# x, x1 and the result kept channel by token: 32x32 transposes on VectorE, the output and the weighted values transposed, the key bias replicated

## Chip, cores and metric

One core of one Trainium2 chip runs the kernel. The metric is device microseconds of one execution.

## The reference

x is a float32 tensor (8, 16, 16, 256): eight images of 256 tokens with 256 channels. Two blocks follow, each with a group norm in front (32 groups of 8 channels) and a residual around it.

```python
x = x + _L0_conv_ref(_gn(x), w_qkv0, w_out0, w_qkv1, w_out1)   # linear attention, 16 heads, along columns and along rows
x = x + _L1_conv_ref(_gn(x), Wq, bq, Wk, bk, Wv, bv, Wo, bo, sigma)
# L1: r_qk = q.k - gw * dist(w) within a row, c_qk the same within a column; softmax of each;
#     out = r_attn @ v + c_attn @ v;  return out @ Wo.T + bo
```

L0 has no softmax: dots = q k^T / 16 and out = dots v, so q (k^T v) is the same. x1 is the sum after the first block, y the sum after the second.

## The kernel before

`build` (from line 43) writes the five engines' programs by hand, with semaphores. One image is a batch of 256 tokens. The loop runs as a software pipeline: in `batch(b)` TensorE makes the queries' products of batch b (`queries`, L1021), the scores of batch b-1, the keys and values of b+1 (`project_kv`), the output projection of b (`project_out`, L1039), q of b+1 (`project_q`), the weights' transposes and weighted values of b-1, the key-value products of b+1 (`key_value`, L1003) and t and the values of b (`project_t`, `project_values`). Batch 0 is written out, batches 1 to 6 are a hardware loop, and the last batch has an end of its own. Most float32 products are split into a high and a low float32r part and done in three passes (`product`, L924; all its matmuls are recorded at L930); in the opening and the end some are plain float32 (L1179, L1193, L1255, L1298).

Layout before. x is loaded twice per batch, tokens on partitions, 1 KB per packet: `x_in` (L212) two batches ahead for the norm, `x_res` (L216) for the residual. TensorE transposes `x_in` into channels on partitions (`transpose_x`, L1129, matmuls at L937), VectorE takes the norm's statistics from PSUM (`moments_of`, L580; `statistics`, L588). `project_out` has the tokens of o as stationary operand, so its result in `y_bank` stands token by channel; VectorE adds `x_res` to it (L734), which gives `x1`; TensorE transposes `x1` too (L1156), and VectorE takes the statistics of that. Then, for both norms together: `group_mean` (L941), `spread` (L598), `group_variance` (L946), `variance` (L610), the inverse root on GpSimd (L306), `coefficients` (L615), and ScalarE's `normalise` (L367) from PSUM. `weighted_values` (L1091) gives tokens on partitions, VectorE adds `x1b` = x1 + bias (GpSimd, L333) in `final_sum` (L687), SP stores `y_out`, 256 KB in packets of 1 KB (L221).

What sets the order around the change. Each engine runs its list in order. VectorE's list of a batch (L711) begins with `split_x` (xn_hi, xn_lo), `low_t` (t_lo, which the scores wait for) and `low_values`, and goes on with four transposes of o (L645), the logits, `split_o`, the reciprocal of the softmax sums (L696), the x1 add, the statistics. GpSimd's list is `turn` (xt_lo L297, xt_hi L300), `weights` (L336), the inverse root and x1b. SP's list is `place_v`: 16 copies from k_v into v_wide, 32 KB each (L246), which `key_value` waits for, 8 per axis, the first 8 when two kv tiles are taken by ScalarE, the others when four are; then the two loads and the store.

The opening is in plain order: loads on both DMA queues, among them the key bias `bk` in 4-byte pieces into a column of `wk_in` (L228); `group_variance(0)` waits for it together with wq and wk, since `fold_g` (L1192) multiplies both; then the first keys and values (`first_kv`), the transposes of wo, q (`first_q`), transposes of x of batch 1, `key_value(0, ...)`. In the end (from L855 and L1248) the steps of batch 7 are split finer, and the result `y_last` is added and stored in two halves (L919, L280).

## Time and profile before

| | us |
|---|---|
| median of 3 runs | 236.09 (235.19 to 236.96) |
| the profiled execution | 236.2 |
| its span, first to last instruction | 234.0 |

The profile is of one execution. A busy time is that of an engine's instructions; the idle time in front of an instruction is put down to what ended last before it. Matmuls are pipelined, so one starts before the former has ended, and the step between two starts is the cost of one. The granted clock is a share of TensorE's full 2.4 GHz.

### The profile page before, as it was taken

How to read it: one execution, taken by the hardware profiler on the slowest of the kernel's cores; microseconds unless marked ns; L12 is line 12 of the kernel's file. 1: busy time of each engine (PE TensorE's matmuls, PEld its weight loads, DVE VectorE, ACT ScalarE, POOL GpSimd, SP SyncE). 2: the span in 40 equal slices, each digit the busy share in tenths (PEclk: the TensorE clock that was granted, in tenths of full speed). 3: DMA queues.
4: the chain of work that ended last, by engine and by line, in shares of the span. 5: the costliest groups of instructions: out<-in, count | busy, mean ns of one | idle time of the engine just before them, and what ended most of it. 6: DMA issues, size and time to landing. Idle time of an engine off the chain costs nothing.

```text
span 234.0 us, 7886 instructions
## 1 busy us (share of the span) xinstructions
PE 211.2 (90%) x3194; PEld 184.9 (79%) x3194; DVE 164.2 (70%) x447; ACT 111.4 (48%) x260; POOL 68.2 (29%) x96
## 2 busy tenths in 40 slices
PE   7199967899899999999999999999999999969984
PEld 7165745788788988898889888997899799958872
DVE  5187449756984599459945994599458946786673
ACT  2064243517373656366545745484539362923441
POOL 6040016004604153414441354126411732012100
PEclk9769999999999999999999999999999999999999
DMA  6962300023002410231023202230123112110002
GB/s 204 334 157 43 65 31 3 20 51 115 4 14 51 119 48 4 51 103 67 0 50 71 103 0 45 50 117 12 39 51 99 35 35 52 49 50 0 0 0 90
DMA packets 16397, 14.22 MB, mean 61 GB/s; under 512 B 3712, under 2 KB 15872, under 8 KB 16384
## 3 DMA queue, kind: packets, MB, share of 16 engines
q1 hardware_dynamic: 15120, 12.40, 20.2%
q10 hardware_dynamic: 1264, 1.64, 2.2%
q8 instruction: 9, 0.15, 0.3%
q14 instruction: 4, 0.03, 0.0%
HBM read 7.74 MB, written 2.10 MB: 42 GB/s over the span
## 4 chain that ended last, share of the span: by engine, by line
PE 57%; DVE 14%; issue 12%; DMA 5%; POOL 3%; ACT 2%; SPq 2%; ACTq 1%; DVEq 1%; POOLq 0%
PE bank L930 20%; PE tiled L930 12%; PE tiled L994 7%; PE tiled L1017 6%; DVE kv L637 5%; DMA wk_in<-in_L_conv_bk_dram 4%; PE tiled L1034 2%; DVE t_lo L701 2%; DVE x L734 2%; PE bank L937 2%; DMA v_wide<-k_v 1%; PE bank L1179 1%; SPq L246 1%; DVE y_out L691 1%; POOL xt_lo L297 1%
## 5 line engine op out<-in xcount | busy, mean ns | idle before, releaser
L406 ACT ACTIVATE o_hi<-o_turned 128x256 fp32r<-128x256 f32 x30 | 12.9, 523 | 33.0 <-DVE o_turned L645 33.0
L306 POOL TENSOR_TENSOR rstd<-var_eps,minus_half 128x4 f32<-128x4 f32 (+1 forms) x10 | 9.3, 929 | 65.8 <-DVE var_eps L613 65.8
L387 ACT ACTIVATE q<-tiled 128x512 f32<-128x512 f32 x16 | 9.6, 597 | 34.9 <-PE tiled L994 32.6
L394 ACT ACTIVATE kv<-tiled,head_scale 128x512 f32<-128x512 f32 x32 | 19.4, 694 | 5.3 <-PE tiled L1017 4.8
L333 POOL TENSOR_TENSOR x1b<-x,bias_out 128x256 f32<-128x256 f32 x14 | 12.5, 909 | 32.0 <-DVE y_out L691 32.0
L645 DVE STREAM_TRANSPOSE o_turned<-tiled 128x512 f32<-128x512 f32 x32 | 20.1, 679 | 0.6 <-PE tiled L1034 0.6
L637 DVE TENSOR_TENSOR kv<-tiled,block_mask 128x1024 f32<-128x1024 f32 x16 | 18.8, 1219 | 2.3 <-PE tiled L1017 2.3
L1034 PE MATMUL tiled<-kv,q 64*32 64x128 f32 x1024 | 16.7, 272 | 3.2 <-issue 1.4
L374 ACT ACTIVATE xn<-bank,nbias,rstd 128x256 f32<-128x256 f32 x30 | 14.6, 564 | 8.6 <-DVE nbias L618 8.6
L297 POOL TENSOR_TENSOR xt_lo<-xn,xn_hi 128x256 fp32r<-128x256 f32 x14 | 16.2, 1180 | 7.6 <-DVE xn_hi L622 7.6
L1034 PEld LDWEIGHTS tiled<-kv,q 64*32 64x32 f32 x1024 | 14.3, 105 | 5.0 <-issue 4.1
L930 PE MATMUL tiled<-wout_hi,o_hi 128*128 128x256 f32 x60 | 17.0, 283 | 1.3 <-DVE o_lo L664 1.3
L1017 PE MATMUL tiled<-v_wide,k_v 64*32 64x128 f32 x1024 | 16.8, 272 | 1.4 <-DMA v_wide<-k_v 0.9
L383 ACT ACTIVATE k_v<-bank 128x512 f32<-128x512 f32 x24 | 13.8, 603 | 8.0 <-PE bank L930 4.2
L930 PE MATMUL tiled<-wout_hi,o_lo 128*128 128x256 f32 x60 | 16.9, 281 | 0.0
L1017 PEld LDWEIGHTS tiled<-v_wide,k_v 64*32 64x32 f32 x1024 | 14.2, 105 | 3.3 <-issue 2.5
L930 PE MATMUL tiled<-wout_lo,o_hi 128*128 128x256 f32 x60 | 16.8, 281 | 0.0
L339 POOL TENSOR_TENSOR attn<-exp_col,inv_sum 128x512 f32<-128x512 f32 x6 | 6.3, 1042 | 34.6 <-DVE inv_sum L696 34.6
L585 DVE BATCH_NORM_STATS2 moments<-bank 128x6 f32<-128x256 f32 x32 | 12.2, 421 | 4.7 <-PE bank L937 2.8
L734 DVE TENSOR_TENSOR x<-tiled,x_res 128x512 f32<-128x512 f32 x7 | 4.8, 691 | 13.3 <-PE tiled L930 13.3
L664 DVE TENSOR_TENSOR o_lo<-o_turned,o_hi 128x256 fp32r<-128x256 f32 x30 | 13.8, 505 | 0.0
L930 PEld LDWEIGHTS tiled<-wout_hi,o_hi 128*128 128x128 f32 x60 | 11.3, 189 | 2.5 <-DVE o_lo L664 1.0
(274 smaller groups left out, 652.9 us busy)
## 6 DMA issues: line engine op xcount, KB each, us to landing
v_wide<-k_v SPq DMA_DIRECT2D x122, 32.0 KB, 2.0
x_res<-in_x_dram SPq DMA_DIRECT2D x8, 256.0 KB, 3.2
x_in<-in_x_dram SPq DMA_DIRECT2D x8, 256.0 KB, 3.3
out_dram<-y_out SPq DMA_DIRECT2D x7, 256.0 KB, 2.2
wqkv_in<-in_L_conv_w_qkv_dram SPq DMA_DIRECT2D x2, 384.0 KB, 6.5
wqkv_in<-in_L_conv_w_qkv_dram ACTq DMA_DIRECT2D x2, 384.0 KB, 7.6
wout_in<-in_L_conv_w_out_dram SPq DMA_DIRECT2D x8, 64.0 KB, 3.9
wl<-in_L_conv_Wq_dram SPq DMA_DIRECT2D x1, 256.0 KB, 3.5
```

The costliest lines, as they stand in the source:

```text
L297: pool.tensor_tensor(xt_lo[:, c, :].rearrange("p (w h) -> p w h", w=SIDE), by_axis(xn[0][:, c, :], 0), by_axis(xn_hi[0][:, c, :].bitcast(F ...
L374: last = act.activation(xn[k][:, c, :], norm_bank[k][:, c * TOKENS:(c + 1) * TOKENS], ACT.Identity, bias=nbias[:, k, c:c + 1], scale=rstd[ ...
L383: act.activation(k_v[:, axis, t, :, :].rearrange("p i d -> p (i d)"), src[:, :], ACT.Copy).then_inc(kv_taken, 1)
L394: last = act.activation(kv[:, 1, :, :, :, :, head // 2, own].rearrange("p x t c s e -> p (x t c s) e"), tiled[:, 1, :, :].rearrange("p x n ...
L406: last = act.activation(by_axis(o_hi[:, axis, p, :], axis), flipped(axis, p), ACT.Copy)
L637: last = dve.tensor_tensor(kv[:, 0, :, :, :, :, pair, :].rearrange("p x t c s e -> p (x t c s) e"), tiled[:, 0, :, :].rearrange("p x n -> ...
L645: dve.transpose(o_turned[:, axis, t * QUADS:(t + 1) * QUADS, 0:2 * FOUR], tiled[:, axis, t, :].rearrange("p (g k) -> p g k", k=2 * FOUR)). ...
L664: last = dve.tensor_tensor(by_axis(o_lo[:, axis, p, :], axis), flipped(axis, p), by_axis(o_hi[:, axis, p, :].bitcast(FP32), axis), ALU.sub ...
L930: last = pe.matmul(dst, a, b, start=(first and i == 0), stop=(final and i == len(passes) - 1))
L994: last = pe.matmul(q_bank[i][:, m * TOKENS:(m + 1) * TOKENS], w[:, axis, c, m * P:(m + 1) * P], xs[:, c, :], start=(n % 6 == 0), stop=(n % ...
L1017: last = pe.matmul(tiled[pair * PAIR:(pair + 1) * PAIR, r, axis, first:first + P], k_v[rows, axis, t, 0, channels], v_wide[rows, axis, t, ...
L1034: last = pe.matmul(tiled[j * QUAD:(j + 1) * QUAD, axis, t, quad * P:(quad + 1) * P], q[rows, axis, c, tokens], kv[rows, quad // 2, axis, t ...
```

## The change

x is loaded once per batch (`load_x`), in four DMAs that each put blocks of 32 tokens by 32 channels on 32 partitions, 128 bytes to a piece, into `x_blocks`. VectorE transposes the 32x32 blocks (`flip_x`), after which x stands channel by token in `x_new`; `res[0]` and `res[1]` keep it for the residual, GpSimd copying res[1] to res[0] and x_new to res[1] once per batch. `project_out` and `weighted_values` exchange stationary and moving operand, so that x1 and the weighted values come out channel by token; the count and size of their matmuls stay. TensorE's transposes of x and x1 are gone, statistics and `normalise` read SBUF. The result is added in `y_turned`, flipped by VectorE one batch later (`flip_y`) and stored in four DMAs in pieces of 128 bytes. xn_lo moves from VectorE to GpSimd. `bk` is loaded after the other biases, replicated by VectorE (`bk_rep`) and multiplied with wq in two matmuls of their own (`fold_columns`), and `fold_g` has 256 columns instead of 257. `bias_out` gets a column form, `bias_col`, which GpSimd adds to x1 a batch later (`add_bias`). In the end the output projection of the last batch is finished one half of the channels at a time, in two banks, and x1 is transposed back by TensorE for the last sum.

```diff
+            def blocks_of(ap, b):
+
+                return ap[bass.ds(b, 1), :, :].rearrange("z (t l) (c g a) -> g l c (z t) a", l=QUAD, c=CC, a=QUAD)
+
             def load_x(b):
-                sp.dma_start(x_in[:, :, :], x_dram[bass.ds(b, 1), :, :].rearrange("a (t p) d -> p (a t) d", p=P)
-                             ).then_inc(x_loaded, 16)
...
+                for g in range(QUADS):
+                    sp.dma_start(x_blocks[g * QUAD:(g + 1) * QUAD, :, :, :], blocks_of(x_dram, b)[g]).then_inc(blocks_loaded, 16)
...
             def store_y(b):
-                sp.wait_ge(out_ready, b + 1)
...
+                sp.wait_ge(y_flipped, b + 2)
+                for g in range(QUADS):
+                    sp.dma_start(blocks_of(out_dram, b)[g], y_out[g * QUAD:(g + 1) * QUAD, :, :, :]).then_inc(stored, 16)
...
+            sp.dma_start(wk_in[:, :, DIM], bk.rearrange("(c p) -> p c", p=P), allow_slow_non_contiguous=True).then_inc(bias_loaded, 16)
             sp.dma_start(sig[:, :], sigma.rearrange("(a n) -> a n", a=1).partition_broadcast(P)).then_inc(bias_loaded, 16)
-            load_residual(0)
+            load_x(0)
...
+                if has_two:
+                    store_y(b - 2)
                 if x_ahead:
-                    sp.wait_ge(xt_ready[0], b + 3)
-                    load_x(LAST if x_ahead == AGAIN else b + 3)
-                next_residual(b + 1)
-                if has_prev:
-                    store_y(b - 1)
-
-            next_x(1)
+                    next_x(b + 3, LAST if x_ahead == AGAIN else b + 3)
...
+            store_y(LAST - 2)
             store_y(LAST - 1)
...
+                pool.tensor_tensor(xn_lo[0][:, :, :], xn[0][:, :, :], xn_hi[0][:, :, :].bitcast(FP32), ALU.subtract).then_inc(xn_split[0], 1)
...
                 if has_prev:
+                    add_bias(b - 1)
                     weights(b - 1)
...
+                pool.wait_ge(x_flipped, b + 3)
+                pool.wait_ge(x1_ready, b + 1)
+                pool.tensor_tensor(move_gate[:, :], minus_half[:, 0, 0:1], minus_half[:, 0, 0:1], ALU.add)
+                pool.tensor_copy(res[0][:, :, :], res[1][:, :, :]).then_inc(x_moved, 1)
+                pool.wait_ge(x_moved, 2 * b + 1)
+                pool.tensor_tensor(move_gate[:, :], minus_half[:, 0, 0:1], minus_half[:, 0, 0:1], ALU.add)
+                pool.tensor_copy(res[1][:, :, :], x_new[:, :, :]).then_inc(x_moved, 1)
...
+            normalise(0, 1)
             mask_kv(0)
-            normalise(0, 1)
...
+            def flip_x(b, dst):
+
+                dve.wait_ge(blocks_loaded, STORE * (b + 1))
+                if dst is x_new and not (isinstance(b, int) and b == 2):
+                    dve.wait_ge(x_moved, 2 * (b - 2))
+                dve.transpose(dst[:, :, :].rearrange("p c n -> p (c n)"), x_blocks[:, :, :, :].rearrange("p c g a -> p (c g a)")
+                              ).then_inc(x_flipped, 1)
...
+            def flip_y(b):
+
+                dve.wait_ge(out_ready, b + 2)
+                dve.wait_ge(stored, STORE * (b + 2))
+                dve.transpose(y_out[:, :, :, :].rearrange("p c g a -> p (c g a)"), y_turned[:, :, :].rearrange("p c n -> p (c n)")
+                              ).then_inc(y_flipped, 1)
...
-                dve.wait_ge(xn_hi_done[0], b)
-                dve.tensor_tensor(xn_lo[0][:, :, :], xn[0][:, :, :], xn_hi[0][:, :, :].bitcast(FP32), ALU.subtract).then_inc(xn_split[0], 1)
...
                 if has_prev:
+                    flip_y(b - 2)
+                flip_x(b + 2, x_new)
+                if has_prev:
                     invert_sums(b - 1)
                 else:
                     make_mask(2)
+                dve.wait_ge(x_flipped, b + 3)
+                moments_of(0, [x_new[:, c, :] for c in range(CC)])
                 dve.wait_ge(y_ready, b + 1)
-                dve.wait_ge(res_loaded, 16 * (b + 1))
                 dve.wait_ge(x1b_ready, b)
-                dve.tensor_tensor(x1[:, :, :].rearrange("p t d -> p (t d)"), y_bank[:, :],
-                                  x_res[:, :, :].rearrange("p t d -> p (t d)"), ALU.add).then_inc(x1_ready, 1)
-                moments_of(0, b + 2)
-                statistics(b + 2, BOTH, moments_of(1, b))
+                if has_prev:
+                    dve.wait_ge(x_moved, 2 * b)
+                dve.tensor_tensor(x1[:, :, :].rearrange("p c n -> p (c n)"), y_bank[:, :],
+                                  res[0][:, :, :].rearrange("p c n -> p (c n)"), ALU.add).then_inc(x1_ready, 1)
+                dve.wait_ge(x1_ready, b + 1)
+                statistics(b + 2, BOTH, moments_of(1, [x1[:, c, :] for c in range(CC)]))
...
+            flip_x(0, res[0])
             low_qkv(1)
...
+            flip_y(LAST - 2)
             dve.wait_ge(x1b_ready, LAST)
-            for t, done in ((0, x1_half), (1, x1_ready)):
-                dve.tensor_tensor(x1[:, t, :], y_bank[:, t * DIM:(t + 1) * DIM], x_res[:, t, :], ALU.add).then_inc(done, 1)
-            statistics(LAST + 2, ONLY_X1, moments_of(1, LAST, last_x_bank))
+            dve.wait_ge(x_moved, 2 * LAST)
+            for c, done in ((0, x1_half), (1, x1_ready)):
+                dve.wait_ge(y_ready, LAST + c + 1)
+                dve.tensor_tensor(x1[:, c, :], last_y_bank[c][:, 0:TOKENS], res[0][:, c, :], ALU.add).then_inc(done, 1)
+                dve.wait_ge(done, 1 if c == 0 else BATCHES)
+                last = dve.bn_stats(moments[:, 1, c, :], x1[:, c, :])
+            statistics(LAST + 2, ONLY_X1, last)
...
+            flip_y(LAST - 1)
             dve.wait_ge(x1b_ready, BATCHES)
...
+                for m in range(CC):
+                    cols = slice(m * P, (m + 1) * P)
+                    last = product(y_bank[:, m * TOKENS:(m + 1) * TOKENS],
+                                   [((wout_hi[:, axis, p, cols], wout_lo[:, axis, p, cols]),
+                                     (o_hi[:, axis, p, :], o_lo[:, axis, p, :])) for p in range(CC)],
+                                   first=(axis == 1 and m == 0), final=(axis == 0 and m == CC - 1))
...
-                pe.wait_ge(kv_taken, TILES * (b + 1) + TT)
-                transpose_x(b + 2)
-                project_q(b + 1, 0, range(0, 3))
-                pe.wait_ge(x1_ready, b + 1)
-                pe.wait_ge(kv_taken, TILES * (b + 1) + TT + 1)
-                transpose_tokens(x1, norm_bank[1]).then_inc(xt_ready[1], 1)
-                project_q(b + 1, 0, range(3, 12))
+                project_q(b + 1, 0)
                 if has_prev:
                     transpose_weights(b - 1)
+                pe.wait_ge(kv_taken, TILES * (b + 1) + 1)
...
                 if has_prev:
-                    weighted_values(b - 1, 0)
-                    weighted_values(b - 1, 1)
+                    weighted_values(b - 1)
...
-            pe.wait_ge(qk_loaded, 3 * 16)
+            pe.wait_ge(qk_loaded, 2 * 16)
...
+            for m in range(CC):
+                for c in range(CC):
+                    last = pe.matmul(last_y_bank[m][:, 0:TOKENS], wout_in[:, 0, c, m * P:(m + 1) * P], o_last[:, c, :],
+                                     start=False, stop=(c == CC - 1))
+                last.then_inc(y_ready, 1)
+            keep_busy(6)
+            group_mean(LAST + 2, ONLY_X1)
```

On TensorE the piece of a loop batch behind the output projection (L930, in the changed file L978) stands as follows before: products of q (L994) between the transposes of x_in and of x1 (L937).

```order
L1151 ISA
L1130 ISA
L937 MATMUL bank<-ident,x_in 128x128 x4
L994 MATMUL tiled<-xn_hi,wqkv_hi 128x256
L994 MATMUL tiled<-xn_lo,wqkv_hi 128x256
L994 MATMUL tiled<-xn_hi,wqkv_lo 128x256
L1155 REGISTER_ALU
L937 MATMUL bank<-ident,x 128x128 x4
```

The same place now, where the three rows of q ahead of L1135 are the last of twelve that follow the output projection's last product directly; L1135 are the transposes of the weights, L991 is the group mean.

```order
L1042 MATMUL tiled<-xn_hi,wqkv_hi 128x256
L1042 MATMUL tiled<-xn_lo,wqkv_hi 128x256
L1042 MATMUL tiled<-xn_hi,wqkv_lo 128x256
L1135 MATMUL bank<-ident,attn 128x128 x4
L1205 ISA
L990 ISA
L991 MATMUL bank<-mv,group_avg 128x4
```

Both groups of transposes are gone, and nothing stands between the output projection and the weights' transposes but q. On VectorE, in the loop, the piece between the low part of the output (o_lo) and the end of the statistics reads before:

```order
L679 TENSOR_REDUCE neg_max<-log_row 128x2
L680 TENSOR_REDUCE neg_max<-log_col 128x2
L664 TENSOR_TENSOR o_lo<-o_turned,o_hi 128x16x16 x2
L696 RECIPROCAL inv_sum<-exp_sum 128x4
L732 REGISTER_ALU
L734 TENSOR_TENSOR x<-tiled,x_res 128x512
L583 REGISTER_ALU
L585 BN_STATS moments<-bank 128x6 x4
L591 ISA
L592 MEMSET gate 128x1
L595 BN_AGGR mv<-moments 128x2 x4
```

and now, with L608 the flip of the result, L601 that of x, and the statistics of x (x_new) and of x1 apart:

```order
L707 TENSOR_REDUCE neg_max<-log_col 128x2
L691 TENSOR_TENSOR o_lo<-o_turned,o_hi 128x16x16 x2
L607 REGISTER_ALU
L608 STREAM_TRANSPOSE y_out<-y_turned 128x512
L598 ISA
L601 STREAM_TRANSPOSE x_new<-x_blocks 128x512
L722 RECIPROCAL inv_sum<-exp_sum 128x4
L614 BN_STATS moments<-x_new 128x6 x2
L762 REGISTER_ALU
L766 TENSOR_TENSOR x<-tiled,res 128x512
L614 BN_STATS moments<-x 128x6 x2
L620 ISA
```

The flips stand ahead of the reciprocal, and the statistics of x ahead of the x1 add. In the opening VectorE goes from the first normalised x (L813, then its turned copy) to the low weights before:

```order
L618 SCALAR_TENSOR_TENSOR nbias<-gmean,rstd 128x2
L813 TENSOR_SCALAR xn<-tiled,rstd,nbias 128x256
L818 COPY attn<-xn 128x256 x2
L752 SCALAR_TENSOR_TENSOR wqkv_lo<-wqkv_in,wqkv_hi 128x2x256
L754 TENSOR_TENSOR wqkv_lo<-wqkv_in,wqkv_hi 128x2x512
```

and now, where L601 is the flip of batch 0's x:

```order
L647 SCALAR_TENSOR_TENSOR nbias<-gmean,rstd 128x2
L850 TENSOR_SCALAR xn<-tiled,rstd,nbias 128x256
L855 COPY attn<-xn 128x256 x2
L601 STREAM_TRANSPOSE res<-x_blocks 128x512
L784 SCALAR_TENSOR_TENSOR wqkv_lo<-wqkv_in,wqkv_hi 128x2x256
L786 TENSOR_TENSOR wqkv_lo<-wqkv_in,wqkv_hi 128x2x512
```

The flip, which waits for the block load, has come between them.

## Rows read from the trace of the kernel before

**Rows 1.** One steady batch: us; busy PE, PEld, DVE, ACT, POOL; granted clock, DMA share, GB/s.

```profile
130.00:154.00 24.00, 23.44 (x394) 21.42 (x394) 17.93 (x47) 12.94 (x33) 8.74 (x11) 1.00 0.21 55
```

**Rows 2.** Chain of waits, two batches of the loop: start us, us, what.

```profile
121.04 0.70 DVE x L734
...
145.01 0.70 DVE x L734
```

**Rows 3.** Waits of TensorE from 105 to 200 us (four batches): total, times, longest.

```profile
PE bank L930 <- DVE t_lo L701: 1.3, 4, 0.4
```

**Rows 4.** Timeline of TensorE, one batch: start us, us, instruction, [idle before <-releaser].

```profile
144.65 0.60 PE L937 MATMUL bank<-ident,x_in 128*128 128x128 f32 x4
...
146.24 0.36 PE L994 MATMUL tiled<-xn_hi,wqkv_hi 128*128 128x256 f32 x1
...
147.40 0.60 PE L1087 MATMUL bank<-ident,attn 128*128 128x128 f32 x4
147.83 0.31 PE L943 MATMUL bank<-mv,group_avg 128*128 128x4 f32 x2
...
151.26 2.03 PE L1017 MATMUL tiled<-v_wide,k_v 64*32 64x128 f32 x128
```

**Rows 5.** Timeline of VectorE, the same batch.

```profile
142.97 0.18 DVE L696 RECIPROCAL inv_sum<-exp_sum 128x4 f32<-128x4 f32 x1 [1.12 <-ACT exp_col L413]
145.01 0.69 DVE L734 TENSOR_TENSOR x<-tiled,x_res 128x512 f32<-128x512 f32 x1 [1.86 <-PE tiled L930]
...
146.52 0.76 DVE L585 BATCH_NORM_STATS2 moments<-bank 128x6 f32<-128x256 f32 x2 [0.15 <-PE bank L937]
```

**Rows 6.** Groups by line, the whole span: xcount | busy us, mean ns | idle before.

```profile
L645 DVE STREAM_TRANSPOSE o_turned<-tiled 128x512 f32<-128x512 f32 x32 | 20.1, 679 | 0.6 <-PE tiled L1034 0.6
...
L333 POOL TENSOR_TENSOR x1b<-x,bias_out 128x256 f32<-128x256 f32 x14 | 12.5, 909 | 32.0 <-DVE y_out L691 32.0
...
L339 POOL TENSOR_TENSOR attn<-exp_col,inv_sum 128x512 f32<-128x512 f32 x6 | 6.3, 1042 | 34.6 <-DVE inv_sum L696 34.6
```

**Rows 7.** SP's queue, the same batch, its last copy alone, and the copies' landing.

```profile
140.03 10.26 SPq L246 DMA_DIRECT2D v_wide<-k_v  x16
...
149.70 0.59 SPq L246 DMA_DIRECT2D v_wide<-k_v  x1
...
DMA to landing us min/median/max: 1.9/2.0/3.5
```

**Rows 8.** The opening: chain, SP, landing of the residual (last number), VectorE, TensorE.

```profile
2.63 8.52 DMA wk_in<-in_L_conv_bk_dram
...
5.90 1.83 SPq L216 DMA_DIRECT2D x_res<-in_x_dram  x1
...
x_res<-in_x_dram SPq DMA_DIRECT2D x1, 256.0 KB, 8.0
...
15.23 0.69 DVE L752 SCALAR_TENSOR_TENSOR wqkv_lo<-wqkv_in,wqkv_hi 128x512 fp32r<-128x512 f32 x1
...
22.11 0.60 PE L1104 MATMUL bank<-ident,wl 128*128 128x128 f32 x4
```

**Rows 9.** Windows of the opening, and the DMA packets of the second.

```profile
6.00:7.00 1.00, 0.28 (x2) 0.09 (x1) 0.90 (x5) 0.00 (x0) 0.00 (x0) 1.00 1.03 372
10.00:11.00 1.00, 0.00 (x0) 0.00 (x0) 0.00 (x0) 0.00 (x0) 0.00 (x0) 0.50 1.01 236
...
DMA packets 736, 0.24 MB, mean 236 GB/s; under 512 B 508, under 2 KB 736, under 8 KB 736
```

**Rows 10.** The end: VectorE's last sum, and SP's last two stores.

```profile
231.46 0.42 DVE L919 TENSOR_TENSOR q<-tiled,k_v 128x256 f32<-128x256 f32 x1 [1.33 <-PE tiled L1318]
...
230.16 2.10 SPq L280 DMA_DIRECT2D out_dram<-q  x2
```

**Rows 11.** VectorE's two xn_lo lines: duration ns min/median/max.

```profile
L624 DVE TENSOR_TENSOR xn_lo<-xn,xn_hi x7: 691/1107/1108, 37.0 to 180.6; 128x512 fp32r<-128x512 f32 x7
...
L631 DVE TENSOR_TENSOR xn_lo<-xn,xn_hi x7: 691/693/694, 56.0 to 200.6; 128x512 fp32r<-128x512 f32 x7
```

192 lines of the change are left out of this document (95 added, 97 removed).

## The prediction

> **What bounds the kernel now.** I read the busy time of one steady batch first. In 24.00 us TensorE is busy for 23.44 at a granted clock of 1.00, VectorE for 17.93, GpSimd for 8.74 [rows 1]; so a batch costs what TensorE issues in it plus its few waits. The chain of waits then gives the period: the add that makes x1 recurs every 145.01 - 121.04 = 23.97 us, and six such batches run in the loop [rows 2]. TensorE's own waits are few; the longest group is 1.3 us in four batches, 0.32 us each, for t_lo [rows 3]. Next the piece of TensorE's timeline that the change rewrites [rows 4], VectorE beside it [rows 5], and the queue that feeds the next stage: SP issues 16 copies of v_wide in 10.26 us, the last at 149.70, and a copy lands 2.0 us after its issue [rows 7], at 151.70. The second half of the key-value products, which needs it, starts about half of 2.03 us after 151.26 [rows 4], at 152.25. Half a microsecond of slack is all that there is: SP is a second bound right behind TensorE.
>
> **The loop.** The change takes eight 128x128 transposes per batch off TensorE. The stretch from the first of them (144.65) to the group mean (147.83) is 3.18 us [rows 4]. What stays in it is 12 products and four transposes of the weights. The last nine products take 147.40 - 146.24 = 1.16 us, 0.13 each, so 12 take 1.55 us; the four transposes take 147.83 - 147.40 = 0.43 us. That is 1.98 us of work, 1.2 less. But the mean waits for the statistics of x1, and that chain is shorter only by the trip through TensorE: the add starts at 145.01 and takes 0.69 us; today the second pair of statistics starts at 146.52 and the mean follows 1.31 us later [rows 4, 5]. Without the transposes the pair starts at about 145.75, the mean at 147.06. So this stretch gains 0.77 us, and 2.41 - 1.98 = 0.43 us of what the transposes leave free is a new wait of TensorE in front of the mean.
>
> The wait for t_lo goes as well. VectorE no longer makes xn_lo (1.11 us in most batches [rows 11]) ahead of t_lo, so t_lo comes 1.1 us earlier and 0.32 us of waiting [rows 3] ends. TensorE alone would thus gain 1.09 us a batch.
>
> SP takes part of it back. Its 16 copies begin when the second kv tile is taken, which moves earlier with TensorE by those 0.32 us (0.4 at most, as ScalarE is ahead of it), and has 0.5 us of slack; less some 0.1 for the semaphore, it allows 0.75. The smaller number counts.
>
> What is added lies beside this. Two VectorE transposes of 128x512: from SBUF none is in the trace; the ones from PSUM took 0.68 us [rows 6]. Bounds 0.68 and 1.11, the slowest VectorE op of that size on SBUF [rows 11]; taken 0.68, as it is the same operation. They stand ahead of the reciprocal, where VectorE is idle for 1.12 us until the exponentials are done [rows 5], and it arrives there 1.1 us earlier, so 1.36 us fits; without that cover the price would be up to 0.3 us on the weights. GpSimd gets xn_lo, and two copies of 128x512 behind the weights: 1.04 us each by its nearest row, with an upper bound of 2 x 0.91 = 1.82 by the bias add, and 0 below [rows 6]. It loses the bias add from the front of the batch, so xt_lo and xt_hi finish no later than now. The copies end near 147.8, ahead of the variance; queued behind them is the inverse root, whose readers have some 1 us to spare.
>
> A cost remains there. VectorE's xn_lo with two SBUF inputs takes 0.69 us alone and 1.11 beside GpSimd's x1b [rows 11]; the small statistics ops with two SBUF inputs now run beside GpSimd's copies. I count 0.1 us (bounds 0 and 0.4). The Trainium skill (SBUF — State Buffer, section "SBUF: two separate sides") says that VectorE and GpSimd share one port pair by an exclusive lock, the loser waiting for the whole instruction. By that rule the shift would wait for the second copy's end and the upper bound holds; the row shows only 0.42 us of delay for one instruction.
>
> Per batch: 0.75 - 0.1 = 0.65 us (range -0.2 to 1.09). Six loop batches: -3.9 us.
>
> **Small packets.** x is now fetched once per batch and in pieces of 128 bytes, four DMAs of 512 packets, and the result is stored in the same way. No such packet is in the trace. 1 KB packets: 372 GB/s at a busy share of 1.03 is 44 ns each on one of 16 engines. The second from 10 to 11 us moves 508 packets under 512 B and 228 others at a share of 1.01: (16.2 - 228 x 0.044) / 508 = 12 ns [rows 9]. So 128 B lies between 12 and 44 ns, or above if a short store is worse; in bytes it is nearest to the short row, and I take p = 16 ns. A load or store is then 128 x 16 ns = 2.0 us of all engines. In the loop both are issued behind the copies of v_wide, and have from 150.5 to 163.7 us, when the next copies start: 13.2 us for 256 packets per engine, free up to 52 ns.
>
> The Trainium skill (DMA: Bandwidth & Descriptors, "Specifications") says that transfers under 512 bytes miss line rate, since the engine reads, modifies and writes. That speaks against the change; no run here shows it. By that rule p is at the 1 KB packet's price or above it, which is the second or third rival below.
>
> **The opening.** The bias load, 8.52 us on the chain [rows 8], no longer holds up the group variance, and TensorE's first projections come several us earlier. But VectorE now has the first flip of x in front of the low weights, and that waits for the block load. Its predecessor, the residual, landed 5.90 + 8.0 = 13.9 us [rows 8]; with 2048 packets at 16 ns behind the same queue I put the landing at 15.2 and the end of the flip at 15.9, against 15.23 for the low weights now [rows 8]. So VectorE's chain starts 0.7 us later than now, though without its later waits: the low g ends at 20.1 and the transposes of wo start at 20.2 and not 22.11 [rows 8]. TensorE has then stood for almost 4 us; from 10 to 11 us, where it also stands, the granted clock is 0.50 (1.2 GHz) [rows 9], and I count 1.9 us for the products that follow at that clock, which uses the gain up (an estimate, between 0 and the whole 3.9 us of transposes and first q products, if all ran at half rate). The two products of the key bias add 1.1 us; x of batch 1 normalised ahead of the mask takes ScalarE 1.0 us but spares the later wait for xn_lo; the flips of batch 0 come about 0.8 us earlier. At the first output projection I count -0.8 us (bounds -2.5 and +4.4, the latter with p = 57 ns). Batch 0 keeps that, since SP bounds its end.
>
> **The end.** The statistics of the last x1 come 0.7 us earlier by the mechanism of the loop. Then it turns: the flip of batch 6's result stands ahead of the last two sums, and its store, four DMAs of 0.43 to 0.6 us, stands in SP's queue ahead of the last two stores. Those now end in issue at 230.16 + 2.10 [rows 10], the second behind the sum at 231.46 [rows 10]; the flip ends near 229.3, four issues at 231.4, so the last store starts at 232.0, 0.1 later than now, and lands behind 2.0 us of small packets. I count +0.5 us (bounds -0.4 and +4.2).
>
> **Sum.** -3.9 - 0.8 + 0.5 = -4.2 us against the profiled execution's own time, 236.2 us (span 234.0), which lies 0.1 above the median of the three runs, 236.09. 236.2 - 4.2 = 232.0 us. With p above 16 ns the opening grows by 0.128 us per ns. The end is 229.4 + 0.128 p for the store, 1.5 for the packets and the landing of the last two behind it, less 234.0: 0.128 p - 3.1 us, once that exceeds 0.5. The loop holds to 52 ns.
>
> **Rivals.**
> Packets of 28 to 47 ns: the flip of x waits in the opening and the last store in the end. At p = 44 that is +2.8 and +2.5 against -3.9: 236.2 + 1.4 = 237.6 us, no measurable change. For it: the 1 KB row; against it: the 12 ns.
> Packets so slow that they bound the kernel: with p from 48 ns the sum is above +2.4 us, and above 52 ns the copies of v_wide also queue behind the block transfers on SP's queue. At 57 ns the loop's two transfers need 14.6 us of 13.2, so each batch loses 1.4 and gains 0.65: 6 x 0.75 = +4.5, opening +4.4, end +4.2: 249 us, slower. For it: SP has half a microsecond of slack; against it: the short row.
> TensorE sets the pace, since SP's copies follow it more closely or land earlier, and the opening's load is early: -6.5 - 1.5 + 0 = 228.2 us.
> The transposes go but the lock takes their place: the small ops wait for both copies, 0.3 us a batch remain: -1.8 - 0.8 + 0.5, 234.1 us, no measurable change. For it: 0.42 us in one row; against it: the variance has slack.
>
> **How the numbers follow.** Forecast 0.43, the pace of TensorE 0.11, packets of 28 to 47 ns 0.22, the lock 0.06, slow packets 0.18. A measurement of this kernel tells about 1% (2.4 us) from no change: faster 0.54, same 0.28, slower 0.18. The range goes from the 228.2 of the third rival to 239.5, just into the second, and leaves out about 0.18.
>
> **What would show it.** Right: the period of the x1 add near 23.3 us; TensorE idle 0.4 us ahead of the group mean and a little in the second half of the key-value products, put down to v_wide; no wait for t_lo; the first flip on VectorE waiting for blocks until about 15 us; block loads landing in 3 to 4 us. Wrong: a flip of x or a copy of v_wide in the loop that waits for a block transfer; the statistics ops stretched to a microsecond; the mean still near 147.8 in its batch; the last stores landing 3 us later than their issue.

## The result, and the profile after

The changed kernel takes 228.46 us (median of 4 runs, 228.11 to 230.52) against 235.64 us for the kernel before (4 runs); the ratio is 0.971, with a 95% interval of 0.963 to 0.980. The forecast was 232.0. Its profiled execution took 228.57 us with a span of 226.8, where the kernel before had 234.0: 7.2 us less, and 4.2 had been summed. So the first thing to do is to find where the missing 3.0 us stand.

The x1 add on VectorE marks every batch, as before [rows 2]. VectorE's timeline after the change (start us, us, instruction, idle before and its releaser):

```profile
46.00 0.69 DVE L766 TENSOR_TENSOR x<-tiled,res 128x512 f32<-128x512 f32 x1 [1.72 <-PE tiled L978]
69.62 0.69 DVE L766 TENSOR_TENSOR x<-tiled,res 128x512 f32<-128x512 f32 x1 [1.06 <-PE tiled L978]
92.92 0.69 DVE L766 TENSOR_TENSOR x<-tiled,res 128x512 f32<-128x512 f32 x1 [1.05 <-PE tiled L978]
115.92 0.69 DVE L766 TENSOR_TENSOR x<-tiled,res 128x512 f32<-128x512 f32 x1 [1.06 <-PE tiled L978]
138.94 0.69 DVE L766 TENSOR_TENSOR x<-tiled,res 128x512 f32<-128x512 f32 x1 [1.06 <-PE tiled L978]
```

The same add of the kernel before:

```profile
47.84 0.69 DVE L734 TENSOR_TENSOR x<-tiled,x_res 128x512 f32<-128x512 f32 x1 [2.18 <-PE tiled L930]
73.11 0.69 DVE L734 TENSOR_TENSOR x<-tiled,x_res 128x512 f32<-128x512 f32 x1 [1.84 <-PE tiled L930]
97.08 0.69 DVE L734 TENSOR_TENSOR x<-tiled,x_res 128x512 f32<-128x512 f32 x1 [1.86 <-PE tiled L930]
```

The opening, up to the first add, gives 1.84 us (0.8 were forecast). The first period shrinks from 25.27 to 23.62, by 1.65; the second from 23.97 to 23.30; the steady one from 23.97 to 23.02, by 0.95 (0.65 were forecast for each). At the queries of the last batch TensorE is 8.56 us ahead of the kernel before (195.61 against 204.17), and 1.4 of these are lost again at the end; counted from the end of the sixth period (8.01 ahead) it is 0.8, where 0.5 were forecast. So of the missing 3.0 us the opening has 1.0, the first period 1.0 and the steady ones 1.3, less 0.3 at the end.

One steady batch on TensorE, after the change. First a window over it (us; busy PE, PEld, DVE, ACT, POOL; granted clock, DMA share, GB/s), then the timeline:

```profile
115.92:138.94 23.02, 22.78 (x386) 20.55 (x385) 18.48 (x48) 13.18 (x31) 10.69 (x16) 1.00 0.26 46
```

```profile
115.72 0.29 PE L1042 MATMUL tiled<-xn_hi,wqkv_hi 128*128 128x256 f32 x1
...
117.17 0.60 PE L1135 MATMUL bank<-ident,attn 128*128 128x128 f32 x4
117.87 0.39 PE L991 MATMUL bank<-mv,group_avg 128*128 128x4 f32 x2
...
121.38 2.44 PE L1065 MATMUL tiled<-v_wide,k_v 64*32 64x128 f32 x128
...
126.79 2.03 PE L1082 MATMUL tiled<-kv,q 64*32 64x128 f32 x128
128.75 0.39 PE L978 MATMUL bank<-xn_hi,t_hi 128*128 128x256 f32 x1
```

The queries and the first score product in the kernel before:

```profile
132.29 2.03 PE L1034 MATMUL tiled<-kv,q 64*32 64x128 f32 x128
134.65 0.39 PE L930 MATMUL bank<-xn_hi,t_hi 128*128 128x256 f32 x1 [0.32 <-DVE t_lo L701]
```

Read start against start with [rows 4]. From the first q product to the group mean it is now 2.15 us, where it was 3.18: 1.03 gained, of which the weights' transposes leave 0.27 as a wait (0.70 to the mean, where it was 0.43). The key-value products take 2.44 instead of 2.03: 0.41 lost inside them, 0.40 from start to start. From the queries to the first score product it is 1.96 us, where the wait for t_lo made it 2.36 (132.29 to 134.65): 0.40 gained. Less 0.08 for the mean itself, this is 1.03 - 0.40 + 0.40 - 0.08 = 0.95, the change of the period.

SP's queue in the same stretch, and in the next:

```profile
110.88 10.27 SPq L256 DMA_DIRECT2D v_wide<-k_v  x16
121.36 2.99 SPq L232 DMA_DIRECT2D out_dram<-y_out  x4
124.60 2.96 SPq L227 DMA_DIRECT2D x_blocks<-in_x_dram  x4
133.89 10.28 SPq L256 DMA_DIRECT2D v_wide<-k_v  x16
```

The sixteenth copy is issued at 120.6 and lands 2.0 later, at 122.6; in the chain of waits the second half of the key-value products starts at 122.67. SP is done with store and load at 127.6, six microseconds ahead of the next copies, so the small packets take nothing from the loop.

Of the runs below, the profiled executions of e5 and e9 were disturbed: their periods come from stretches at a granted clock of 1.00, and their spans and x1 columns carry no argument.

### The profile page after: what moved, and what is told of

Same layout as the page of the kernel before. It is cut to its first block, busy times and chain, and to the rows that moved or that the text cites. A ratio compares the mean times of both kernels' runs of the same rounds, so it can differ in the third digit from the quotient of the medians.

```text
span 226.8 us, 7872 instructions
## 1 busy us (share of the span) xinstructions
PE 206.8 (91%) x3132; PEld 180.2 (79%) x3132; DVE 172.4 (76%) x464; ACT 113.5 (50%) x259; POOL 80.7 (36%) x129
## 4 chain that ended last, share of the span: by engine, by line
PE 54%; SPq 17%; DVE 11%; issue 9%; DMA 4%; ACT 3%; POOL 1%; POOLq 0%; DVEq 0%
PE bank L978 23%; SPq L256 12%; PE tiled L978 8%; PE tiled L1082 6%; PE tiled L1065 5%; PE bank L1106 3%; PE tiled L1042 3%; DMA v_wide<-k_v 3%; SPq L227 2%; DMA x_blocks<-in_x_dram 1%; DVE x L766 1%; PE bank L1111 1%; DVE moments L614 1%; ACT kv L409 1%; DVE wqkv_lo L786 1%
## 5 line engine op out<-in xcount | busy, mean ns | idle before, releaser
L302 POOL TENSOR_TENSOR xn_lo<-xn,xn_hi 128x512 fp32r<-128x512 f32 x7 | 9.0, 1279 | 39.9 <-DVE xn_hi L651 39.9
L1065 PE MATMUL tiled<-v_wide,k_v 64*32 64x128 f32 x1024 | 18.4, 273 | 2.1 <-ACT q L402 0.9
L978 PE MATMUL tiled<-o_hi,wout_hi 128*128 128x256 f32 x60 | 17.2, 286 | 1.9 <-DVE o_lo L691 1.9
L978 PE MATMUL tiled<-o_hi,wout_lo 128*128 128x256 f32 x60 | 17.2, 286 | 0.0
L978 PE MATMUL tiled<-o_lo,wout_hi 128*128 128x256 f32 x60 | 17.1, 286 | 0.0
L691 DVE TENSOR_TENSOR o_lo<-o_turned,o_hi 128x256 fp32r<-128x256 f32 x30 | 16.2, 586 | 0.0
L978 PEld LDWEIGHTS tiled<-o_hi,wout_hi 128*128 128x128 f32 x60 | 11.5, 191 | 2.8 <-DVE o_lo L691 2.1
L978 PEld LDWEIGHTS tiled<-o_lo,wout_hi 128*128 128x128 f32 x60 | 11.5, 191 | 0.6
L978 PE MATMUL bank<-wqkv_hi,xn_hi 128*128 128x512 f32 x28 | 11.7, 416 | 0.0
L978 PEld LDWEIGHTS tiled<-o_hi,wout_lo 128*128 128x128 f32 x60 | 11.5, 192 | 0.0
```

What stands on the lines that cost most here:

```text
L691: last = dve.tensor_tensor(by_axis(o_lo[:, axis, p, :], axis), flipped(axis, p), by_axis(o_hi[:, axis, p, :].bitcast(FP32), axis), ALU.sub ...
L978: last = pe.matmul(dst, a, b, start=(first and i == 0), stop=(final and i == len(passes) - 1))
L1065: last = pe.matmul(tiled[pair * PAIR:(pair + 1) * PAIR, r, axis, first:first + P], k_v[rows, axis, t, 0, channels], v_wide[rows, axis, t, ...
```

## The experiments

All of them start from the changed kernel, unless said. Every time is the median of its runs, the ratio is to the kernel before in the same comparison; x1 is the start of the first x1 add, the period lies between the fourth and the fifth.

| run | us | ratio (95%) | span | x1 | period |
|---|---|---|---|---|---|
| before | 235.64 | 1 | 234.0 | 47.84 | 23.97 |
| changed | 228.46 | 0.971 (0.963 to 0.980) | 226.8 | 46.00 | 23.02 |
| e1_last_stores | 227.76 | 0.958 (0.950 to 0.966) | 226.4 | 46.26 | 23.01 |
| e2_split_copies | 224.96 | 0.951 (0.943 to 0.959) | 222.6 | 45.81 | 22.63 |
| e3_xnlo_vector | 230.35 | 0.974 (0.968 to 0.980) | 229.0 | 46.48 | 23.25 |
| e4_bias_early | 230.59 | 0.977 (0.972 to 0.982) | 228.0 | 47.04 | 23.03 |
| e5_flip_behind | 227.26 | 0.958 (0.951 to 0.965) | 228.9 | 46.02 | 23.04 |
| e6_transposes_back | 235.95 | 0.997 (0.992 to 1.001) | 234.6 | 45.11 | 24.04 |
| e7_load_twice | 229.20 | 0.969 (0.964 to 0.975) | 227.8 | 46.27 | 23.04 |
| e8_copies_twice | 228.91 | 0.972 (0.965 to 0.979) | 226.0 | 44.45 | 23.27 |
| e9_true_transposes | 229.66 | 0.962 (0.955 to 0.969) | 228.7 | 48.32 | 23.11 |
| e10_before_split (from before) | 237.05 | 1.001 (0.997 to 1.004) | 234.2 | 48.34 | 23.97 |
| c1_four_edits | 222.05 | 0.938 (0.933 to 0.942) | 220.6 | 42.72 | 22.62 |
| c2_early_flip | 222.17 | 0.940 (0.937 to 0.943) | 221.3 | 44.32 | 22.61 |

The period repeats within 0.03 us between runs whose loops are alike, the first x1 add only within 2 us (44.45 to 46.48 where nothing in the opening was touched), so the loop is read from periods and the opening with care.

### SP's copies: e2_split_copies and e10_before_split

```diff
-                place_v(b + 1, 0)
+                place_v(b + 1, 0, range(SEQS - 4))
...
                 take_kv(b + 1, 3)
+                act.wait_ge(kv_taken, TILES * (b + 2))
+                for s in range(SEQS - 4, SEQS):
+                    tokens = slice(s * SIDE, (s + 1) * SIDE)
+                    act.dma_start(v_wide[tokens, 0, :, s % NEAR, :], k_v[tokens, 0, :, 1, :]).then_inc(v_placed[0], 16)
                 take_q(b + 1, 0)
```

> The changed kernel, with 4 of the 16 copies of v_wide per loop batch issued from ScalarE's queue, in the 2.3 us that ScalarE idles before it takes q. Theory: SP's copies bound the loop batch of the changed kernel; TensorE waits 0.41 us in each second half of the key-value products. Then that stretch falls from 2.44 to 2.03 us, the period of the x1 add from 23.02 to about 22.6, and the span by 2.4 us, to 224.4. Rival: TensorE's own work sets 23.0 and the wait is given back elsewhere: period within 0.1 of 23.0, span within 0.6 us of 226.8. Rival two: DMA issues delay ScalarE's q by some 0.5 us and the period grows to 23.4.

> The kernel before, with 4 of the 16 copies of v_wide per batch issued from ScalarE's queue, as in the run that took the changed kernel's period from 23.02 to 22.65. Theory: in the kernel before the copies have 0.5 us to spare, so nothing is gained: period 23.9 to 24.0, span within 0.6 of 234.0; SP becomes the bound only by the change. Rival: SP holds the kernel before as well, and its period falls by 0.3 us or more.

The key-value products of e2 on TensorE, and its window over one batch:

```profile
120.11 2.03 PE L1070 MATMUL tiled<-v_wide,k_v 64*32 64x128 f32 x128
```

```profile
114.66:137.29 22.63, 22.52 (x386) 20.55 (x385) 18.41 (x48) 13.10 (x31) 10.71 (x16) 1.00 0.27 46
```

The 0.41 us inside the products are gone and the period is 22.63, as the first theory has it. The span fell by 4.2 and not 2.4; 1.5 of that comes only behind the last wait for o_lo (e2 is 2.66 us ahead there and 4.17 at the last sum) and has another cause, told below with the end. The same edit on the kernel before changes nothing: period 23.97 in both, and the time within 0.4%. Shown by the pair: SP's sixteen copies bind the changed kernel by 0.39 us a batch, and did not bind the one before. The Trainium skill (Perfetto Trace Analysis, "Optimization Strategies", "DMA Optimizations") says that spreading DMAs over the engines that can issue them may help where descriptor generation is the bottleneck, and names as its sign that the engine looks busy with slices. By that sign both kernels look alike here, with 10.3 us of slices, and the run on the kernel before shows that the sign alone does not tell: it paid only where the queue was late.

### What the transposes themselves cost: e6_transposes_back and e9_true_transposes

```diff
+                pe.wait_ge(kv_taken, TILES * (b + 1) + TT)
+                turn_nothing(bank[0])
-                project_q(b + 1, 0)
+                project_q(b + 1, 0, range(0, 3))
+                pe.wait_ge(kv_taken, TILES * (b + 1) + TT + 1)
+                turn_nothing(bank[6])
+                project_q(b + 1, 0, range(3, 12))
```

In e9 `turn_nothing` is four transposes of the identity; in e6 it is four plain 128x128 matmuls on the identity.

> The changed kernel, with eight 128x128 matmuls per batch put back on TensorE where the transposes of x and x1 stood (their results are not used). Theory: they are 1.2 us of TensorE's time, of which the changed kernel hides 0.27 in the wait ahead of the group mean and 0.41 in the wait for v_wide, so a batch costs 0.5 us more: period 23.5, span 226.8 + 6 x 0.5 = 229.9. Rival, TensorE's work is all that counts: period 24.2, span 234. Rival, SP's copies alone set the pace: period within 0.1 of 23.0.

> The changed kernel, with eight 128x128 transposes per batch (of the identity, their results are not used) where those of x and x1 stood; the run with plain matmuls in their place gave 1.62 us of work and not the transposes' own 0.35 + 0.41 = 0.76 us. Theory: of 0.76 us the changed kernel hides up to 0.68 (0.27 of wait ahead of the group mean, 0.41 of wait for v_wide), as it hid 0.6 of 1.62 there; so a batch grows by 0.1 us only, period 23.1, span about 227.5 (end and opening apart, which move by 1.5 us with the clock). Rival: TensorE's work counts in full, period 23.8, span 231.5.

TensorE in e6, then in e9, with e9's window:

```profile
119.33 1.06 PE L1002 MATMUL bank<-ident 128*128 128x128 f32 x8
120.14 0.36 PE L1042 MATMUL tiled<-xn_hi,wqkv_hi 128*128 128x256 f32 x1
```

```profile
118.27 0.60 PE L1007 MATMUL bank<-ident 128*128 128x128 f32 x4
```

```profile
118.46:141.57 23.11, 23.11 (x394) 21.37 (x393) 18.40 (x47) 13.16 (x31) 10.71 (x16) 1.00 0.26 45
```

e6 came out at 24.04, near its rival and far from the 23.5 expected, because the dose was wrong: four plain fp32 matmuls stand in the trace as eight (x8) and take 0.81 us from 119.33 to 120.14, so 1.62 us went back and not 1.2. Of these 0.60 were hidden. e9 puts eight transposes back, 0.35 us for each four (118.27 to 118.62, and the same again), where 0.35 and 0.41 had been [rows 4]. Its period is 23.11, only 0.09 above the changed kernel's; 23.1 was expected. TensorE has no idle time left there (23.11 busy of 23.11). So in the changed kernel the eight transposes as such are worth 0.09 of the 0.95 us a batch. The other 0.86 are waits: 0.23 for x1 (the idle time of the second group of transposes), 0.40 for t_lo, and some 0.2 in the stretch around the mean.

The 0.09 holds because SP binds. TensorE does not wait for v_wide in e9 (its key-value products take 2.03 us), nor in e2; between these two the period differs by 23.11 - 22.63 = 0.48 us. That is what the transposes cost TensorE, and 0.39 of it disappears in the changed kernel's wait for SP's copies.

### xn_lo back on VectorE: e3_xnlo_vector

```diff
-                pool.tensor_tensor(xn_lo[0][:, :, :], xn[0][:, :, :], xn_hi[0][:, :, :].bitcast(FP32), ALU.subtract).then_inc(xn_split[0], 1)
...
                 dve.tensor_copy(xn_hi[0][:, :, :], xn[0][:, :, :]).then_inc(xn_hi_done[0], 1)
+                dve.wait_ge(xn_hi_done[0], b)
+                dve.tensor_tensor(xn_lo[0][:, :, :], xn[0][:, :, :], xn_hi[0][:, :, :].bitcast(FP32), ALU.subtract).then_inc(xn_split[0], 1)
```

> The changed kernel, with xn_lo back on VectorE ahead of t_lo, as before the change. Prediction's term: that move takes away 0.32 us a batch of waiting for t_lo. In the changed kernel t_lo ends at 127.9 and the first product that reads it starts at 129.1; xn_lo with 0.7 to 1.1 us ahead of it would end t_lo at 128.6 to 129.0, in time. Theory now: the wait does not come back, period 23.0 to 23.1, span within 0.6 us of 226.8; the 0.32 us went because the whole chain from the group mean is earlier, not because xn_lo left. Rival, the prediction's: the period grows by 0.2 to 0.3 us, span up by 1.5 to 2.

```profile
117.12:140.37 23.25, 22.81 (x386) 20.59 (x385) 18.71 (x48) 13.04 (x31) 9.87 (x15) 1.00 0.26 45
```

The key-value products and the first score product on TensorE in e3, then t_lo on VectorE, ScalarE's takes of the first two kv tiles, and SP's next copies:

```profile
122.58 1.16 PE L1066 MATMUL tiled<-v_wide,k_v 64*32 64x128 f32 x64
124.07 1.15 PE L1066 MATMUL tiled<-v_wide,k_v 64*32 64x128 f32 x64 [0.33 <-DMA v_wide<-k_v]
...
130.17 0.39 PE L979 MATMUL bank<-xn_hi,t_hi 128*128 128x256 f32 x1
```

```profile
129.20 0.87 DVE L728 SCALAR_TENSOR_TENSOR t_lo<-bank,c,t_hi 128x256 fp32r<-128x256 f32 x2
```

```profile
134.38 1.10 ACT L397 ACTIVATE k_v<-bank 128x512 f32<-128x512 f32 x2
```

```profile
135.50 10.27 SPq L256 DMA_DIRECT2D v_wide<-k_v  x16
```

The second of these takes in the changed kernel, and both in the kernel before:

```profile
133.27 0.60 ACT L398 ACTIVATE k_v<-bank 128x512 f32<-128x512 f32 x1 [0.40 <-PE bank L978]
```

```profile
138.88 1.12 ACT L383 ACTIVATE k_v<-bank 128x512 f32<-128x512 f32 x2
```

The period grows by 0.23, the number of the rival, but not by the rival's way. TensorE does not wait for t_lo: it is done at 130.07 (12.95 us after the x1 add and not 12.02), and the first score product starts at 130.17, so it comes in time, as the theory of this run said. What grows is the wait for v_wide: the second half of the key-value products starts 1.49 us after the first half, where it was 1.29 (121.38 to 122.67). On VectorE xn_lo also stands ahead of the transposes of o. ScalarE's o_hi waits for these, and its takes of the kv tiles come behind o_hi: in e3 it takes the first two without idle time, where in the changed kernel the second one waited 0.40 us for TensorE. So SP's copies start 18.38 us after the x1 add (117.12 to 135.50) and not 17.97 (115.92 to 133.89). xn_lo on VectorE thus costs 0.23 us a batch through SP, which binds, and not through t_lo. What it would cost through t_lo without SP's bound, this run does not show, since the longer wait for v_wide stands ahead of it.

### GpSimd's copies and the lock: e8_copies_twice

```diff
+                pool.tensor_copy(x_spare[:, :, :], res[1][:, :, :])
                 pool.tensor_copy(res[0][:, :, :], res[1][:, :, :]).then_inc(x_moved, 1)
...
+                pool.tensor_copy(x_spare[:, :, :], x_new[:, :, :])
                 pool.tensor_copy(res[1][:, :, :], x_new[:, :, :]).then_inc(x_moved, 1)
```

> The changed kernel, with GpSimd's two copies of 128x512 each done twice (the second into a tile that nothing reads), so that they reach to 119.7 and lie beside VectorE's small statistics ops with two SBUF inputs at 118.5 to 119.05. Theory: these ops are not held up by more than 0.1 us in all, period 23.0. Rival, the lock: a subtraction of 0.16 us waits for the end of a copy of 0.61, the chain of statistics grows by 0.5 to 1.2 us, the group variance moves from 119.64 to 120 or later, and the period grows by 0.3 us or more.

In the changed kernel GpSimd's second copy, and VectorE's first subtraction of the statistics:

```profile
117.78 0.61 POOL L342 COPY res<-x_new 128x512 f32<-128x512 f32 x1
```

```profile
118.49 0.16 DVE L633 TENSOR_TENSOR shift<-mv,gmean 128x4 f32<-128x4 f32 x1
```

In e8 the third and fourth copy, and the same operations on VectorE:

```profile
117.89 0.61 POOL L346 COPY x_spare<-x_new 128x512 f32<-128x512 f32 x1
118.45 0.62 POOL L347 COPY res<-x_new 128x512 f32<-128x512 f32 x1
```

```profile
118.04 0.48 DVE L638 TENSOR_TENSOR shift<-mv,gmean 128x4 f32<-128x4 f32 x1
118.56 0.52 DVE L640 TENSOR_TENSOR shift<-shift 128x4 f32<-128x4 f32 x1
```

The lock is there. An operation of 0.16 us takes 0.48 and 0.52; the first ends at 118.52, when the third copy does (118.50), the second at 119.08, when the fourth does (119.07). What VectorE makes next, at_lo for the weighted values, comes later by that, and TensorE waits 0.22 us for it. The period grows by 0.25, and my theory of this run was wrong; the two operations grew by 0.68, and the changed kernel's wait for v_wide (0.41), which is gone here, hid most of the rest. The Trainium skill (SBUF — State Buffer, "SBUF: two separate sides") says that the loser waits for the whole instruction; here the trace agrees with it to 0.02 us, where the 0.42 us of the trace before had made me doubt it. The changed kernel escapes by a tenth of a microsecond: its second copy ends at 118.39, and the subtraction starts at 118.49, because a copy takes 0.61 us where 1.04 had been put.

### Small packets: e7_load_twice

The six block loads of the loop are issued a second time, into a tile of their own.

> The changed kernel, with each of the six block loads of the loop issued a second time into a tile of its own that nothing reads: 512 more packets of 128 bytes per DMA, 2048 per batch. Theory: a packet takes 13 to 15 ns of an engine and both loads lie in the 13 us between two rows of copies, and SP's four more issues (3 us) end near 130.5, ahead of 133.9: period within 0.1 of 23.0, span within 0.6 of 226.8. Rival: small packets hold up the copies of v_wide or SP, and each batch is 0.3 us or more longer.

The period is 23.04, the time 229.20 us. 2048 more packets a batch change nothing in the steady loop. Their price is read best where nothing else runs, at the end of c1_four_edits, first the window:

```profile
217.50:218.50 1.00, 0.00 (x0) 0.00 (x0) 0.00 (x0) 0.00 (x0) 0.00 (x0) 1.00 1.01 141
```

Then the packets of the same stretch in the view of the DMA:

```profile
DMA packets 1116, 0.14 MB, mean 141 GB/s; under 512 B 1113, under 2 KB 1116, under 8 KB 1116
```

16 engines x 1.01 us / 1116 = 14.5 ns a stored packet of 128 bytes; 16 had been taken. In bytes this is 141 GB/s, where 1 KB packets moved 372 [rows 9]. A loaded one is no dearer: from 126 to 127 us the changed kernel moves 650 packets of a block load at a share of 0.51, 12.6 ns each. So the Trainium skill's rule that transfers under 512 bytes miss line rate (DMA: Bandwidth & Descriptors, "Specifications") agrees with the trace as to the rate; that engines would be held for the time of a 1 KB packet or more, as I had put the rule into a rival, does not.

### The opening: e4_bias_early, e5_flip_behind

e4 loads the key bias where it stood, and TensorE waits for it ahead of the group variance; e5 puts `flip_x(0, res[0])` behind the two `low_qkv`.

> The changed kernel, with the key bias loaded in its old place and TensorE waiting for it ahead of the group variance again. Theory: the group variance goes back from 6.79 to about 11.2, the normalised x and its turned copies end near 15 and not 10.4; but the flip waits for blocks until 14.4 anyway, so VectorE's chain loses only some 0.5 to 1.0 us, and the first x1 add goes from 46.0 to 46.5 to 47.0. Rival: the earlier bias is the whole gain of the opening, and the x1 add goes back to 47.8.

> The changed kernel, with the flip of batch 0's x on VectorE behind the low weights and not ahead of them. Theory: in the opening the flip's wait of 4.0 us for the block load is on VectorE's chain, but SP's ten copies of v_wide (19.94 to 26.9, landed at 28.9) hold the next stage as well, so little is given back: the low weights start near 10.6 and not 15.08, the wo transposes near 16 and not 19.35, the first x1 add comes 1.1 us earlier (44.9 and not 46.0), through ScalarE's earlier normalisation. Rival, VectorE alone sets the opening: the x1 add 3.4 us earlier, 42.6. Rival, nothing hangs on it: 46.0 within 0.3.

First the changed kernel: VectorE's flip, TensorE's transposes of wo, and three windows, of which the last is that of the products behind those transposes:

```profile
14.44 0.71 DVE L601 STREAM_TRANSPOSE res<-x_blocks 128x512 f32<-128x512 f32 x1 [4.00 <-DMA x_blocks<-in_x_dram]
```

```profile
19.35 0.63 PE L1156 MATMUL bank<-ident,wl 128*128 128x128 f32 x4 [1.81 <-DVE g_lo L797]
```

```profile
8.00:9.00 1.00, 1.00 (x4) 0.82 (x3) 0.64 (x2) 0.48 (x2) 1.00 (x3) 0.50 1.02 399
9.00:10.00 1.00, 1.00 (x3) 0.80 (x3) 0.88 (x3) 1.00 (x3) 1.00 (x3) 0.50 1.04 380
...
20.00:21.00 1.00, 1.00 (x6) 0.87 (x6) 0.93 (x6) 0.00 (x0) 0.00 (x0) 1.00 0.74 135
```

Then e4's group variance, which waits as it did in the kernel before, and e5's first key-value products:

```profile
10.57 0.59 PE L997 MATMUL bank<-shift,group_avg 128*128 128x2 f32 x2 [4.26 <-DMA wk_in<-in_L_conv_bk_dram]
```

```profile
24.97 1.23 PE L1065 MATMUL tiled<-v_wide,k_v 64*32 64x128 f32 x64 [4.44 <-DMA v_wide<-k_v]
```

e4 has the first x1 add 1.04 us later than the changed kernel, the upper end of what was expected. The flip starts at 14.52 there, as before the edit (14.44), but without waiting, and g_lo at 19.51 instead of 18.52. That points to about 1 us for the early group variance; as openings that nobody touched spread over 2 us, one run neither fixes the size nor rules out the rival (47.8). In e5 the steps come as the first theory has it, the low weights at 10.90 and the transposes of wo at 16.47, and with the flip out of the way TensorE stands 4.44 us for the copies of v_wide, since SP begins them behind its block loads and the eight loads of the output weights. The first x1 add at 46.02 is not where the theory has it (44.9) but where the second rival has it, so what the flip alone is worth stays open. The two edits that free SP as well are in c1.

### The end, and a faster version: e1_last_stores, c1_four_edits, c2_early_flip

In e1 the last two stores are issued from ScalarE's queue. c1 joins e2 and e5, moves the loads of `wout_in` behind SP's `place_v(0, 0)`, and issues two of the four block stores of batch 6 and one of the last two stores from ScalarE's queue. c2 is c1 with

```diff
             for t in range(TT):
...
+                if t == 0:
+                    final_sum(LAST - 1, bank[5])
+                    flip_y(LAST - 1)
-            final_sum(LAST - 1, bank[5])
-            flip_y(LAST - 1)
```

> The changed kernel, with the last two stores issued from ScalarE's queue and not from SP's. Theory: the last store loses 1.56 us because it stands behind four block stores in SP's queue (the last sum comes 8.78 us earlier than in the kernel before, the end only 7.2). Then the last store is issued at 223.2 and not at 224.4, and the span shrinks by about 1.2 us, from 226.8 to 225.6. Rival: the last landing is late because the block store's 512 packets are still under way; then the issue comes earlier but the span stays within 0.4 us of 226.8.

> The changed kernel with four edits: 4 of 16 copies of v_wide per batch on ScalarE's queue; the flip of batch 0's x behind the low weights; the eight loads of the output weights behind SP's first copies of v_wide and not ahead of them; in the end two of the four block stores and one of the last two stores on ScalarE's queue. Theory: period 22.65; SP's first ten copies start near 18 and not 20 and the flip holds nothing up, so the first x1 add comes 2 to 3.4 us earlier, at 42.6 to 44; the last store lands 1.3 us earlier against the last sum. Span 226.8 - 2.8 - 2.5 - 1.3 = 220.2, between 218.5 and 222. Rival, the opening is held by TensorE's own products once SP is free: first x1 add at 45 or later, span 222 to 223.

> The kernel with four edits, and the last-but-one result summed and flipped on VectorE behind the first half of the last weights, about 1.1 us earlier. In the two runs that moved the last stores to other queues, the DMA engines were busy at a share of 0.85 to 1.07 with the blocks of that flip until 1 us before the end. Theory: these packets (2048 of 14.6 ns on 16 engines, 1.9 us) set the end, not the place in a queue; then the last store lands 2.5 to 3.0 us behind the last sum and not 3.8, while the last sum comes 0.6 us later, as the second half of the weights now waits behind sum and flip: span 219.7 to 220.3 against 220.6. Rival: the distance from last sum to end stays at 3.8, and the span grows to 221.2.

The changed kernel's last sum and SP's stores, to be held against [rows 10]:

```profile
222.68 0.42 DVE L967 TENSOR_TENSOR q<-tiled,k_v 128x256 f32<-128x256 f32 x1 [1.16 <-PE tiled L1359]
```

```profile
221.24 2.61 SPq L232 DMA_DIRECT2D out_dram<-y_out  x4
223.89 1.10 SPq L286 DMA_DIRECT2D out_dram<-q  x2
```

From the last sum to the end of the span it is 2.54 us before, 4.12 after, 3.59 in e1, 3.81 in c1 and 2.63 in c2. Moving the stores to another queue gave back 0.5 us and not 1.2, since the DMA engines were busy with the blocks of the flip (two of the windows of e1, last columns clock, DMA share, GB/s):

```profile
223.50:224.00 0.50, 0.00 (x0) 0.00 (x0) 0.00 (x0) 0.00 (x0) 0.00 (x0) 1.00 1.05 210
...
225.00:225.50 0.50, 0.00 (x0) 0.00 (x0) 0.00 (x0) 0.00 (x0) 0.00 (x0) 1.00 1.01 152
```

Starting those packets earlier, in c2, gave back 1.2 us of that distance; the last sum pays for it, as the second half of the weights waits behind sum and flip, and the time of c2 is that of c1. The rule of the Trainium skill (DMA: Bandwidth & Descriptors, "Rules for kernel authors") that spreading DMAs over queues saves only issue time, as all run on the same 16 engines, agrees with e1.

c1 is, with c2, the fastest version: 222.05 us, 0.938 of the kernel before, with the intervals of c1 and of the changed kernel apart. Its period is 22.62, and SP begins its first copies at 17.86 instead of 19.94:

```profile
17.86 7.25 SPq L250 DMA_DIRECT2D v_wide<-k_v  x10
```

```profile
42.72 0.69 DVE L773 TENSOR_TENSOR x<-tiled,res 128x512 f32<-128x512 f32 x1 [0.76 <-PE tiled L985]
```

The first x1 add comes 3.28 us earlier than in the changed kernel, inside the 2 to 3.4 expected, but c2, with the same opening, has it at 44.32, only 1.68 earlier. At the queries of batch 0 the granted clock was 1.00 in c1 and in e8, whose opening is the changed kernel's (44.45), and fell to 0.50 in c2 and in the changed kernel (46.00). Like held against like, the edits give 1.7 us both times, less than expected, and the rest of the 3.28 goes with the clock. How much of the opening is each edit's, these runs don't tell.

## Why the prediction was right or wrong, point by point

**What bounds the loop.** Right in kind: TensorE first, SP half a microsecond behind it, and after the change SP is the bound, which e2 with e10 shows by 0.39 us a batch. The gain was put at 0.65 and was 0.95. From SP's start to the second half of the key-value products it was 12.22 us (140.03 to 152.25) and is 11.79 (110.88 to 122.67): the slack gave 0.43, about what was put. From there to SP's next start it was 11.74 (152.25 to 163.99) and is 11.22 (122.67 to 133.89): 0.52 and not 0.32. So the step that failed is the size of the t_lo term, the time by which SP starts earlier, and with it the remark that ScalarE is ahead of TensorE there. 0.32 was the idle time of the row; from start to start the wait for t_lo gave 0.40. And in the kernel before ScalarE was late: it took the first two kv tiles one right after the other behind o_hi (138.88), and SP started 5.38 us after the first score product (134.65 to 140.03), where it is now 5.14 (128.75 to 133.89). That is 0.24 more, of which the stretch between the key-value products and the queries takes 0.12 back. e3 shows what the 0.24 hang on: with xn_lo back on VectorE 0.23 us a batch are lost, by this way and without any wait for t_lo. So xn_lo's move was worth 0.23 where the prediction has 0.32, and for another reason.

**TensorE alone.** Put at 1.09 us, measured at 1.34 in e2, where SP no longer binds. The stretch to the mean gained 1.03 instead of 0.77: the wait that the transposes leave is 0.27 and not 0.43, as the x1 add starts 0.20 us after the first product behind it and not 0.36, and the mean follows the second pair of statistics by 1.22 and not 1.31. The mechanism, that the mean waits for a shorter chain and not for TensorE, was right: of the 0.70 us of transposes that e9 puts back, 0.48 show against e2.

**The first period.** Here the forecast missed 1.0 us. The prediction treats it as one of six loop batches, 0.65, and 1.65 came. In the kernel before, that period holds VectorE's one-off work on the value weights ahead of the mask of kv, and TensorE waited 0.54 us for that mask; the period was 1.3 us longer than a steady one. The queries of that period in the kernel before:

```profile
60.22 2.18 PE L1034 MATMUL tiled<-kv,q 64*32 64x128 f32 x128 [0.54 <-DVE kv L637]
```

After the change the mask starts 8.85 us after the x1 add and not 9.89, and that wait is gone. e6 bears it out: with 1.62 us put back the wait for kv returned with 0.5 us. The period went to 25.78, of which another 1.0 is a gap on TensorE for which the profile shows no wait. I had read the loop in steady batches only.

**The lock.** Its price was put at 0.1 and was 0, by luck of 0.1 us: the lock is real (e8) and the rival's mechanism was right, but a copy takes 0.61 us and ends before the statistics. The nearest row, a product with a broadcast operand, was the wrong neighbour for a copy.

**Small packets.** Right, and the term that mattered most for the chances: 14.5 ns measured, 16 taken. Block loads and stores fit between the copies, and a second load changes nothing (e7).

**The opening.** The gain was 1.84 and not 0.8, with the runs of the same opening between 1.4 and 3.4. The 0.8 does not follow from the terms written for it: the clock uses up the earlier transposes, the key bias adds 1.1, the flips give 0.8, and the spared wait for xn_lo has no figure. The flip waited as forecast, but until 14.44 and not 15.2, and the transposes of wo came at 19.35 and not 20.2. The step that failed is the clock: 1.9 us were counted for products behind them at 1.2 GHz, and TensorE had stood only 1.81 us there and ran them at a granted clock of 1.00. The lower level, 0.50, had come earlier, from 8 to 10 us, on products ahead of the flip, for which VectorE waited until 14.44 anyway; it came again at the queries of batch 0, which took 2.77 us instead of 2.02.

**The end.** The sign and the place were right, the size of the store's term not. The forecast had 0.7 us from the statistics and 1.2 lost behind the block store; measured, the store costs 1.58 (4.12 - 2.54), and the gain between the last queries and the last sum is 0.22. There the changed kernel's TensorE stands 1.93 us for o_lo and the granted clock falls to 0.50 from 202.2 to 205.5; the last eight products take 3.03 us, in e2 1.89 at 1.00. This goes one way in one run and the other way in the next (1.89 to 3.15 us over the runs), which makes spans of single runs uncertain by some 1.5 us. From the last queries to the last sum it is 27.29 us before, 27.07 after and 25.51 in e2, so where the clock holds the gain is 1.78. Some 0.6 of it belong to the kernel before: TensorE has a gap of 1.41 us inside these queries there, for which the profile shows no wait and for which VectorE's transposes of o wait 0.56 us. e10 and e9 have such a gap, the changed kernel has none, and its cause stays open.

So the likeliest case came true in direction and in what was said to wait, but the number came out as the third rival's (228.2), which is also the edge of the range. Part of that rival did happen: SP's copies follow TensorE more closely, by the 0.24 us at ScalarE, and the block load of the opening is early (the flip at 14.44 and not 15.2). But the copies did not land earlier (2.0 us, as before), TensorE does not set the pace, as e2 shows, and 1.0 us of the distance is the first period, which no rival names. That the time still lies in the range, 0.3 us inside its edge, is luck.

## What to carry to other kernels

When work is taken off the engine that bounds a loop, count first the waits that end with it: here the transposes' own time was worth 0.09 us of 0.95, as a second bound hid 0.39 of its 0.48, and the waits were worth the rest. Then look for the second bound and measure its slack from start to start over the whole cycle, as idle times of single rows understate it; one run that relieves the suspected queue, on both kernels, tells at once which of the two it binds. And read the first batch by itself, since what stands there once can hold the loop's first period.

## What the runs showed of the hardware that was not expected

A copy of 128x512 on GpSimd takes 0.61 us and holds up a small operation of VectorE with two SBUF inputs until its very end (0.16 us became 0.48 and 0.52 in e8). A plain fp32 matmul of 128x128 stands in the trace as two matmuls, a transpose as one: four of the former take 0.81 us from start to start, four transposes 0.35 to 0.44. A 32x32 block transpose of 128x512 on VectorE from SBUF to SBUF takes 0.66 to 0.71 us, as from PSUM (0.68). A packet of 128 bytes takes 14.5 ns of a DMA engine when it is stored to HBM (c1, 141 GB/s over 16) and 12.6 ns when it is loaded.
